# Both ends of the attention: where batch 7 is projected, where stack 2 is loaded, and how the FFN's first tiles start

## The edit

In the head, `project_qk` and `project_v` of batch 7 go from the turn h = 10 to h = 3 and 4 of step -1, and from h = 5 on each turn has one more 128 x 128 product whose result nobody reads (`keep_busy`). VectorE's part for batch 7 goes from h = 11 to h = 5, and the middle part of batch 7 goes from VectorE to ScalarE. Stack 2 is loaded in step -1 instead of step 0, and the parts of batches 4 to 7 are sent in step 0. In the last step, table 0 is made at h = 3, 5, 6 instead of 6, 8, 10, the weights of tiles 0 and 1 are placed at h = 12 and 13, and the first two tiles' rows are transposed at h = 15 and taken from PSUM by VectorE. Behind the pipeline every engine's order is written anew, with the products of the first tiles further up.

```diff
+        def rT_bank(i):
+            return ps_max[1][:, i * P:i * P + P] if i < 2 else ps_rT[i % 2][:, 0:P]
...
                     stack_rest(1)
+                    send_parts(2)
                     shift_rows(0, 0)
-                    for b in range(2, NB - 1):
-                        send_parts(b)
+                    stack_most(2)
+                    stack_rest(2)
+                    send_parts(3)
                     return
                 if e:
                     shift_rows(n, 1)
                 if n == 0:
-                    send_parts(NB - 1)
-                if n + 2 < NB:
+                    for b in range(4, NB):
+                        send_parts(b)
+                if 0 < n < NB - 2:
                     stack_most(n + 2)
                     stack_rest(n + 2)
...
+            def keep_busy():
+                nc.tensor.matmul(ps_exp[0][:, 0:P], wv_sb[:, :], wqk_sb[:, 0, :], start=True, stop=True)
...
-                    if n < 0 and h == 10:
+                    if n < 0 and h == 3:
                         project_qk(NB - 1)
+                    if n < 0 and h == 4:
                         project_v(NB - 1)
+                    if n < 0 and h > 4:
+                        keep_busy()
...
-                    if h == 4 and n == NB - 1:
-                        count(0, ps_max[0], s_smax, NB * HEADS)
+                    if h == 2 and n == NB - 1:
+                        count(0, ps_max[0], s_smax, NB * HEADS - 1)
+                    if h == 15 and n == NB - 1:
+                        pe.wait_ge(s_smax, NB * HEADS)
+                        rows_T(0)
+                        rows_T(1)
...
             zn_T(D_)
+            product(0, 0)
             pe.wait_ge(s_u, 2 * NB)
             pe.wait_ge(s_yn, 2 * C)
             ctx_tile(C, 0)
+            product(0, 1)
             two_tiles(D_, ps_d, s_znT, D_ + 1, znT, attn_w_sb[:, :], P, s_aw_ps)
-            rows_T(0)
             pe.wait_ge(s_ctx, 2 * C + 1)
             ctx_tile(C, 1)
-            rows_T(1)
-            product(0, 0)
             rows_T(2)
             product(1, 0)
+            down_product(0)
+            product(1, 1)
             ctx_T(C)
-            product(0, 1)
-            product(1, 1)
+            rows_T(3)
+            product(2, 0)
             two_tiles(C, ps_c, s_ctxT, C + 1, ctxT, wo_sb[:, :], P, s_y_ps)
-            h_T(D_)
-            down_product(0)
-            product(2, 0)
-            two_tiles(D_, ps_d, s_tT, D_ + 1, tT, gate_w_sb[:, :], EXPERTS, s_lg_ps)
             product(2, 1)
             down_product(1)
-            rows_T(3)
+            product(3, 0)
             down_product(2)
+            h_T(D_)
...
+            def last_middle_part():
+                act.wait_ge(s_rest, NB)
+                nc.scalar.copy(parts[:, NB - 1, :, 1, :], rest1[:, (NB - 1) % 2]).then_inc(s_mid, 1)
...
-                    if n < 0 and h == 10:
+                    if n < 0 and h == 3:
                         v_out(NB - 2)
                         high_part(NB - 1)
                         v_out(NB - 1)
+                        last_middle_part()
...
+            def first_row_T(i):
+                dve.wait_ge(s_rT_ps, 2)
+                nc.vector.tensor_scalar(rT[:, i, :], rT_bank(i), norms_sb[:, 2:3], norms_sb[:, 3:4], ALU.mult, ALU.add).then_inc(s_rT, 1)
...
-                    if n < 0 and h == 11:
+                    if n < 0 and h == 5:
                         rest_of(NB - 1)
-                        middle_part(NB - 1)
...
-                    if h in (6, 8, 10) and n == NB - 1:
-                        table_part(0, h // 2 - 3)
+                    if h in (3, 5, 6) and n == NB - 1:
+                        table_part(0, (3, 5, 6).index(h))
+                    if h in (12, 13) and n == NB - 1:
+                        dve.wait_ge(s_wffn, 32 * NB)
+                        place_weights(h - 12)
+                    if h == 15 and n == NB - 1:
+                        first_row_T(0)
+                        first_row_T(1)
```

More of the change, by code:

```diff
@@ L560, in count, with rows_T, product, down_product @@
                 nc.tensor.matmul(bank_[:, 0:EXPERTS], ones_b[:, :], before[:, COUNTED[k] % 2, :], start=True, stop=True).then_inc(s_cnt_ps, 1)
+            def rows_T(i):
+                wait(pe, s_rin[i % RING], 16 * (i // RING) + 16)
+                wait(pe, s_rT, i - 1)
+                wait(pe, s_res, i - 2)
+                nc.tensor.transpose(rT_bank(i), rows_in[:, i % RING, 0:P], ident).then_inc(s_rT_ps, 1)
+            def product(i, half):
+                p = i % 2
+                wait(pe, s_wn, i + 1)
+                wait(pe, s_rT, i + 1)
+                wait(pe, s_hid, i - 1)
+                bank_, done = ((ps_gate, s_gate), (ps_up, s_up))[half]
+                for k in range(IC):
+                    last = nc.tensor.matmul(bank_[p][:, k * P:k * P + P],
+                                            w_now[:, p, half * INTER + k * P:half * INTER + k * P + P],
+                                            rT[:, p, :], start=True, stop=True)
+                last.then_inc(done, 1)
+            def down_product(i):
+                p = i % 2
+                table_ready(pe, i)
+                col = pe.value_load(table[0:1, 2, i:i + 1], min_val=0, max_val=(EXPERTS - 1) * INTER)
+                wait(pe, s_hid, i + 1)
+                wait(pe, s_res, i - 1)
+                if i < FIRST[2]:
+                    pe.wait_ge(s_rT, i + 2)
+                for k in range(IC):
+                    last = nc.tensor.matmul(res_bank(i), hidT[:, p, k * P:k * P + P],
+                                            down_sb[:, bass.ds(col + k * P, P)], start=(k == 0), stop=(k == IC - 1))
+                last.then_inc(s_res_ps, 1)
             def step(n, m, e, c, d):
@@ L636, in _ @@
             pipeline(step)
[L638 to L667, removed]
             D_, C = NB - 2, NB - 1
@@ L678, in _ @@
             ctx_tile(C, 0)
+            product(0, 1)
             two_tiles(D_, ps_d, s_znT, D_ + 1, znT, attn_w_sb[:, :], P, s_aw_ps)
-            rows_T(0)
             pe.wait_ge(s_ctx, 2 * C + 1)
             ctx_tile(C, 1)
-            rows_T(1)
-            product(0, 0)
             rows_T(2)
             product(1, 0)
+            down_product(0)
+            product(1, 1)
             ctx_T(C)
-            product(0, 1)
-            product(1, 1)
+            rows_T(3)
+            product(2, 0)
             two_tiles(C, ps_c, s_ctxT, C + 1, ctxT, wo_sb[:, :], P, s_y_ps)
-            h_T(D_)
-            down_product(0)
-            product(2, 0)
-            two_tiles(D_, ps_d, s_tT, D_ + 1, tT, gate_w_sb[:, :], EXPERTS, s_lg_ps)
             product(2, 1)
             down_product(1)
-            rows_T(3)
+            product(3, 0)
             down_product(2)
+            h_T(D_)
             rows_T(4)
-            product(3, 0)
+            product(3, 1)
+            two_tiles(D_, ps_d, s_tT, D_ + 1, tT, gate_w_sb[:, :], EXPERTS, s_lg_ps)
+            rows_T(5)
             product(4, 0)
-            rows_T(5)
-            product(3, 1)
+            down_product(3)
+            product(4, 1)
+            product(5, 0)
             places(D_)
-            product(4, 1)
-            down_product(3)
-            product(5, 0)
+            product(5, 1)
             down_product(4)
             rows_T(6)
-            product(5, 1)
+            product(6, 0)
+            down_product(5)
             rows_T(7)
-            product(6, 0)
+            product(6, 1)
             count(1, ps_d, s_pl, D_ + 1)
-            product(6, 1)
-            down_product(5)
             product(7, 0)
+            rows_T(8)
             down_product(6)
-            rows_T(8)
             product(7, 1)
@@ L722, in _ @@
             zn_T(C)
-            rows_T(9)
             product(8, 1)
@@ L726, in _ @@
             two_tiles(C, ps_d, s_znT, C + 1, znT, attn_w_sb[:, :], P, s_aw_ps)
-            product(9, 0)
-            product(9, 1)
+            rows_T(9)
             down_product(8)
             rows_T(10)
+            product(9, 0)
+            rows_T(11)
             product(10, 0)
+            product(9, 1)
+            product(10, 1)
             down_product(9)
[L733 to L737, removed]
             h_T(C)
             down_product(10)
+            product(11, 0)
+            two_tiles(C, ps_d, s_tT, C + 1, tT, gate_w_sb[:, :], EXPERTS, s_lg_ps)
+            rows_T(12)
+            product(11, 1)
+            rows_T(13)
             product(12, 0)
-            two_tiles(C, ps_d, s_tT, C + 1, tT, gate_w_sb[:, :], EXPERTS, s_lg_ps)
+            places(C)
+            product(12, 1)
             down_product(11)
-            rows_T(13)
-            product(12, 1)
+            count(2, ps_c, s_yn, 2 * NB)
             product(13, 0)
-            places(C)
             down_product(12)
             rows_T(14)
-            count(2, ps_c, s_yn, 2 * NB)
             product(13, 1)
+            product(14, 0)
```

(138 more changed lines are left out.)

## The computation

```python
x = x + layernorm(attention(layernorm(x), w_q, w_k, w_v, w_o))      # scores / sqrt(128), 16 heads
z = layernorm(x)
h = z + layer_norm(z, ln1) @ attn_w.T
t = layer_norm(h, ln2)
rw, e = softmax(top_2(t @ gate_w.T))
for each token and each of its two experts e:
    out += rw * ((silu(t @ gate_proj[e].T) * (t @ up_proj[e].T)) @ down_proj[e].T)
x = x + layernorm(h + out)
```

## The kernel as it stood

| what | value |
|---|---|
| time of the profiled execution | 334.09 us |
| its span in the trace | 332.2 us |
| TensorE matmul busy | 286.1 us (86%) |
| VectorE busy | 228.9 us (69%) |
| ScalarE busy | 168.9 us (51%) |
| GpSimd busy | 174.8 us (53%) |
| mean granted TensorE clock | 0.938 |
| share of the chain that ended last | TensorE 58%, VectorE 23% |

### Its profile

How to read it: one execution, slowest core, us unless ns; L and a number is a source line. 1 busy time by engine, 2 the same in 40 slices (tenths; PEclk the granted TensorE clock), 3 DMA queues, 4 the chain that set the end, 5 groups by cost and what they waited for, 6 DMA issues and landing times.

```text
span 332.2 us, 7621 instructions
## 1 busy us (share of the span) xinstructions
PE 286.1 (86%) x2384; PEld 214.3 (64%) x2384; DVE 228.9 (69%) x666; ACT 168.9 (51%) x368; POOL 174.8 (53%) x310
## 2 busy tenths in 40 slices
PE   0787699999999999999988799999999999998640
PEld 0573354546565656565534689989899999995320
DVE  6678585779797979798864468867865555552170
ACT  2553256777877777777876443343332333330060
POOL 4376130032567677676777766756732444443072
PEclk9978658999999999999995999999999999998985
DMA  7144655352535353530342211112223111000712
GB/s 208 44 123 156 206 150 152 97 158 92 153 97 162 108 163 100 160 114 27 98 129 60 57 31 44 44 43 71 91 74 76 45 42 42 16 18 8 241 43 95
DMA packets 24565, 31.88 MB, mean 96 GB/s; under 512 B 3727, under 2 KB 19218, under 8 KB 23520
## 3 DMA queue, kind: packets, MB, share of 16 engines
q1 hardware_dynamic: 22192, 27.08, 27.7%
q0 software_dynamic: 2336, 4.34, 4.0%
HBM read 22.21 MB, written 9.52 MB: 95 GB/s over the span
## 4 chain that ended last, share of the span: by engine, by line
PE 58%; DVE 23%; DMA 4%; POOL 4%; issue 4%; ACT 3%; SPq 0%; POOLq 0%; ACTq 0%; DVEq 0%
PE ps L651 20%; DVE neg_max L1044 12%; PE ps L665 11%; PE ps L507 7%; PE ps L480 5%; PE ps L493 3%; PE ps L464 3%; PE ps L529 2%; DMA stacks<-shiftT 2%; DMA stacks<-routed_results 2%; POOL routed_rows L1521 1%; PE ps L642 1%; ACT probs L837 1%; DVE ctx_sb L1058 1%; DVE h_sb L1066 1%
## 5 line engine op out<-in xcount | busy, mean ns | idle before, releaser
L1044 DVE TENSOR_REDUCE neg_max<-ps 128x2 f32<-128x512 f32 x128 | 84.6, 685 | 19.4 <-PE ps L480 18.0
L837 ACT ACTIVATE probs<-ps 128x512 f32<-128x512 f32 x128 | 73.9, 596 | 30.9 <-PE ps L493 29.8
L651 PE MATMUL ps<-rT,w_now 128*128 128x128 f32 x624 | 79.3, 276 | 0.6 <-issue 0.6
L651 PEld LDWEIGHTS ps<-rT,w_now 128*128 128x128 f32 x624 | 74.8, 192 | 1.0 <-issue 0.8
L1586 POOL DMA_INDIRECT routed_results<-early,rows_in x39 | 45.6, 1170 | 48.8 <-DVE early L1199 43.5
L480 PE MATMUL ps<-stacks 72*128 72x256 bf16 x256 | 52.6, 290 | 6.3 <-DVE neg_max L1044 5.6
L493 PE MATMUL ps<-stacks 74*128 74x256 bf16 x256 | 51.2, 284 | 3.7 <-ACT probs L837 2.8
L929 ACT ACTIVATE silu<-ps 128x512 f32<-128x512 f32 x39 | 23.3, 597 | 59.0 <-PE ps L651 57.6
L665 PE MATMUL ps<-down_sb,hidT 128*128 x312 | 42.4, 279 | 3.5 <-ACT rT L923 1.5
L665 PEld LDWEIGHTS ps<-down_sb,hidT 128*128 128x128 f32 x312 | 37.9, 192 | 5.1 <-issue 4.8
L480 PEld LDWEIGHTS ps<-stacks 72*128 72x128 bf16 x256 | 19.5, 102 | 33.3 <-DVE neg_max L1044 22.6
(11 more groups left out here) (157 smaller groups left out, 383.1 us busy)
## 6 DMA issues: line engine op xcount, KB each, us to landing
stacks<-qk_parts SPq DMA_DIRECT2D x42, 192.0 KB
gate_up_sb<-gate_up_dram SPq DMA_DIRECT2D x8, 512.0 KB
qk_parts<-gate_up_sb SPq DMA_DIRECT2D x16, 192.0 KB, 2.2
rows_in<-routed_rows SPq DMA_DIRECT2D x39, 66.0 KB, 1.9
down_sb<-down_dram SPq DMA_DIRECT2D x8, 256.0 KB
stacks<-routed_results SPq DMA_DIRECT2D x6, 256.0 KB, 5.2
stacks<-qk_parts SPq DMA_DIRECT2D x12, 96.0 KB
out_dram<-stacks SPq DMA_DIRECT2D x8, 128.0 KB, 1.8
```

Of the source, the lines that this page charges most:

```text
L651: last = nc.tensor.matmul(bank_[p][:, k * P:k * P + P], w_now[:, p, half * INTER + k * P:half * INTER + k * P + P], rT[:, p, :], start=Tru ...
L837: nc.scalar.activation(probs[:, h % 8, :, :].rearrange("p t s -> p (t s)"), ps_exp[h % 2][:, :], ACT.Exp, scale=SCALE).then_inc(s_exp, 1)
L1044: nc.vector.tensor_reduce(neg_max[:, b % 2, :, h:h + 1], ps_max[h % 2][:, :].rearrange("p (t k) -> p t k", t=QT), AX.X, ALU.max, negate=Tr ...
```

## Expected

VectorE was taken to bound the head's first max scores, TensorE the FFN. Terms of nearly 3.06, 2 and 2 us sum to 7 us, giving 327 us (profiled) or 331.6 us (median); forecast 329.5 us, between 323 and 337.5.

## Measured

Slower: a run takes 1.2% more time than it did.

The changed kernel is slightly slower: its time is 1.0117 of that of the kernel before, with a 95% interval of 1.0092 to 1.0142.

A forecast was written before the change was run, and what follows sets the result against it.

The forecast's parts named there:

- I expect nearly all of the 3.06 us back.: Head: batch 7's projection moved behind the second max product should recover nearly all of VectorE's 3.06 us idle time.
- If the spare products hold 2.4 GHz ... 2 us.: Head: TensorE at 2.4 GHz instead of 1.2 lets VectorE set the pace in max scores and first value products; 2 us.
- With first rows and weights ready and the waiting transposes pushed back, I take 2 us.: FFN start, 188 to 190 us, TensorE busy only 0.44 of 2 us: filling this idle time wins 2 us.
- The earlier table alone brings little.: Last step: row loads begin 2.40 us behind the last scatter, which is not moved, so an earlier table brings little.
- The way to slower that was named: Head: clock falls anyway, 11 spare products cost 0.5 us each, 5.5 us; table delays tail; 341 us; over 2% slower 0.09.
- the 5 us of the sum: Head's share of the predicted 7 us: nearly all of VectorE's 3.06 us idle time plus 2 us from the clock.
- the end's 2 us: FFN start: the 2 us predicted from filling TensorE's idle time between 188 and 190 us.
- the forecast's 327 us: Whole kernel: the profiled 334.09 us less the summed 7 us; off the median 338.63 us it was 331.6 us.

## Review

### Why the prediction was wrong

The forecast was 329.5 us, faster by 2 to 3%; the kernel became 1.2% slower (1.0092 to 1.0142 by its interval).

**The main cause.** Every eight heads' exponential scores need a set of shift rows, 8 KB that are sent to the q stack by a transfer. The change issues the six loads of stack 2, 192 KB each and some 1.15 MB together, ahead of the second set of batch 0. These 8 KB then took 5.32 us to land, TensorE stood idle for 5.14 us, the granted clock fell from 1.00 to 0.50 in the wait, and TensorE ran at half speed for some 13 us. The gain of the head, 6.88 us by the eighth exponential, was lost there: 4.4 us in the wait and 4.6 us in the 25 us behind it. When only the six loads were put back behind these rows, the ratio went from 1.0117 to 0.9946 (0.9878 to 1.0014).

That it is mostly the traffic, and less the turn in the issuing queue, is shown by the travel times: 1.95 and 2.02 us for rows sent with little beside them, 5.3 to 6.0 us behind stack 2's loads in the changed kernel and its variants, 6.04 us of these on another engine's queue. The turn in the queue cost the changed kernel 2.88 us before the rows were issued.

Putting the loads back is not the whole remedy: 0.9946 is still short of the forecast's 2 to 3%. Another late set costs time too. In a kernel that held the other bulk back until the rows had landed, the third set went behind stack 2's loads instead, took 6.02 us and stopped TensorE for 3.15 us; there, putting the loads ahead of the second set again changed nothing that can be told apart (1.0151 and 1.0123, with overlapping intervals).

**"I expect nearly all of the 3.06 us back."** Right as far as it goes: the stop of VectorE for batch 7's projection went, and the first exponential came 4.76 us earlier, to which the higher clock adds its part. The step that failed is the one that was not taken: the prediction summed what the moved projection and the clock bring and gave no price at all to the moved transfers, though the exponential scores wait for a transfer too. What stood in place of that zero is the wait of 5.14 us and the half speed behind it. In the kernel before, the stop for the projection had hidden the first rows' travel, and the second rows were issued 0.03 us after they were ready, with stack 2's loads behind them. In the changed kernel the first rows were issued only 1.02 us earlier (34.75 against 35.77 us), and the second stood 2.88 us in the queue. Who moves the scores up by 5 us needs the rows 5 us earlier as well.

**"If the spare products hold 2.4 GHz ... 2 us."** This term is for products that nobody reads and that keep TensorE's clock up. The condition held through the max scores: the clock was 1.00 from 16 to 44 us, where it was 0.50 from 32 to 38 us before. Without the spare products it fell again to 0.50 by 36 us. In a head whose shift rows travelled with little beside them, they were worth more than the 2 us: with them the ninth exponential stood at 45.49 us, without them at 49.01 us. But they stand only in the max scores of the first step, and the wait for the rows comes after them. In the changed kernel the term's sign turned: 25 us of the timeline that took 24.90 us before took 29.51 us after.

**"With first rows and weights ready and the waiting transposes pushed back, I take 2 us."** Wrong. This is the idle time of TensorE at the start of the FFN. With this end alone and the old head, the ratio was 1.0003 (0.9943 to 1.0064). The hole was filled, 2.10 us more of TensorE between 186 and 192 us; but TensorE was idle 1.60 us longer between 200 and 260 us. Filling a hole did not bring the work behind it forward; what held that work was not tested.

**"The earlier table alone brings little."** Right: row loads still began 2.38 us behind the last scatter (2.40 us before).

**The way to slower that was named**, spare products at half speed in the order of the maxes, did not happen; the clock stayed up there.

**How good the forecast was without the wait.** With the second rows sent from ScalarE's queue, one execution had almost no wait of this kind: it took 326.62 us, with the head 5.04 us ahead, against the 5 us of the sum. That it meets the forecast's 327 us is in part luck, for the end's 2 us were not there by themselves. Four later executions of the same kernel took 336.76 us or more; in the one that was profiled the first rows landed later, TensorE waited 1.44 us for them, and the clock fell. So the gain is there but hangs on when 8 KB land. What made the first rows land later in the second case is open (loads that wait for the stores ahead of those rows also began later, at 39.38 against 38.46 us), and a kernel in which none of the sets of rows has bulk ahead of it was not tried.

### What to carry to other kernels

Before moving compute forward, list the small transfers that it waits for, with their issue and landing times, and see what would travel ahead of them after the move; a gap that is closed may have been hiding a transfer's travel time. Bulk loads that are not needed soon belong behind the small ones, and another issuing engine did not get the small ones past them here. A wait can cost about twice its length when the clock falls in it: here 4.4 us by the wait and 4.6 us by the half speed behind it.

### What the runs showed of the hardware

A transfer of 8 KB took about 2.0 us with little beside it and 5.3 to 6.0 us with some 1.15 MB of loads issued just ahead of it, a factor of about three. The Trainium skill, page "DMA: Bandwidth & Descriptors", section "Issuing engines are not separate DMA queues", says that issuing from several engines saves only the issue; the 6.04 us of the rows that ScalarE sent itself agree with it.

A stop of 1.44 us of TensorE, after 1.93 busy us of the two just before it, was followed by a granted clock of 0.50 (1.2 GHz) and 22 us at that level although TensorE was busy for 1.70 to 2.00 us of every two; after the stop of 5.14 us it was 0.50 until past 62 us, some 13 us from TensorE's restart.

An edit that only took one small transfer off a queue made the kernel before 2.0% slower (1.0117 to 1.029): in its trace the queue's next loads started 4.3 us earlier and went ahead of that transfer, which took 7.42 us. An issuing queue's order is also what keeps bulk back.
